# Taking the mean off the columns of w_ffn in place of centring h, and one instruction for the gated t

## The diff under test

The mean of a row of h times w equals the row times the column means of w, so the mean is taken off each column of w_ffn once: two matmuls with a constant matrix of 1/256 put the column means in every partition, and one VectorE instruction subtracts them from the plain w_ffn before it is split. The transposes then read x1. The load of w_ffn is issued before that of w_o. The exponentials of the gate go to SBUF in place of PSUM, and one instruction multiplies t by the reciprocal and the exponentials.

```diff
 # sync, step(T)
                 if T == 2:
+                    load_weight(4)
                     load_weight(5)
-                if T == 4:
-                    load_weight(4)
                 load_x(T)
 # gpsimd
+            pool.memset(share[:], 1.0 / DIM).then_inc(s_const, 1)
 # scalar, high_weights(n)
-                act.wait_ge(s_w[n], 16)
+                if n == W_FFN:
+                    act.wait_ge(s_wc, 1)
+                else:
+                    act.wait_ge(s_w[n], 16)
 # vector
+            def centre_ffn_weights():
+                dve.wait_ge(s_wmean, 1)
+                nc.vector.tensor_tensor(plain(W_FFN), plain(W_FFN), ps[:, B_O, 0:FFN_OUT].unsqueeze(1).to_broadcast([P, KC, FFN_OUT]), ALU.subtract).then_inc(s_wc, 1)
...
-            def centre_h(T):
-                if live(T):
-                    dve.wait_ge(s_hmv, done(T))
-                    if live(T - 2):
-                        dve.wait_ge(s_ht, done(T - 2))
-                    nc.vector.tensor_scalar(hc[:, T % 2], x1[:, T % DEEP], h_mv[:, T % DEEP, 0:1], None, ALU.subtract).then_inc(s_hc, 1)
...
-            def gate_share(T):
-                if live(T):
-                    dve.wait_ge(s_grd, done(T))
-                    nc.vector.tensor_tensor(gate[:, T % DEEP], g_exp, g_rden[:, T % DEEP].to_broadcast([P, EXPERTS]), ALU.mult).then_inc(s_gate, 1)
 # gate_t(T)
-                    nc.vector.tensor_tensor(tg[:, T % 2], ps[:, B_FFN, DIM:DIM + ER].rearrange("p (e r) -> p e r", e=EXPERTS),
-                                            gate[:, T % DEEP].unsqueeze(2).to_broadcast([P, EXPERTS, RANK]), ALU.mult).then_inc(s_tg, 1)
+                    nc.vector.scalar_tensor_tensor(tg[:, T % 2], ps[:, B_FFN, DIM:DIM + ER].rearrange("p (e r) -> p e r", e=EXPERTS), g_rden[:, T % DEEP],
+                                                   g_exp[:, T % DEEP].unsqueeze(2).to_broadcast([P, EXPERTS, RANK]), ALU.mult, ALU.mult).then_inc(s_tg, 1)
 # vector, step(T)
+                if T == 2:
+                    centre_ffn_weights()
                 norm_k(T - 2)
...
-                centre_h(T - 5)
...
-                gate_share(T - 6)
 # tensor
+            def mean_ffn_weights():
+                pe.wait_ge(s_w[W_FFN], 16)
+                for c in range(KC):
+                    last = nc.tensor.matmul(ps[:, B_O, 0:FFN_OUT], share[:], plain(W_FFN)[:, c], start=c == 0, stop=c == KC - 1)
+                last.then_inc(s_wmean, 1)
 # transpose_h(T)
-                pe.wait_ge(s_hc, done(T))
-                transpose_blocks(B_HT, hc[:, T % 2], KC).then_inc(s_ht, 1)
+                pe.wait_ge(s_x1, done(T))
+                transpose_blocks(B_HT, x1[:, T % DEEP], KC).then_inc(s_ht, 1)
 # tensor, step(T), before scores(T - 2, 3)
+                    if T == 2:
+                        pe.wait_ge(s_wc, 1)
 # tensor, step(T), behind transpose_x(T)
+                if T == 1:
+                    mean_ffn_weights()
```

More of the change, by code:

```diff
@@ L29 @@
 MASKED, HIGHEST = 1e30, 3e38
-CONSTANTS = 7
+CONSTANTS = 8
 WEIGHT_PARTS = KC + 5
@@ L105, in layer @@
         nw, qk_w = sb("nw", [P, 2]), sb("qk_w", [P, 1])
-        ident, bar_later, bar_earlier = sb("ident", [P, P]), sb("bar_later", [P, P]), sb("bar_earlier", [P, P])
+        ident, bar_later, bar_earlier, share = (sb(n, [P, P]) for n in ("ident", "bar_later", "bar_earlier", "share"))
         mask_band = sb("mask_band", [P, SPAN])
@@ L112, in layer @@
         x_stats, x_mv, x_ve, x_rstd = sb("x_stats", [P, DEEP, 6]), sb("x_mv", [P, DEEP, 2]), sb("x_ve", [P, DEEP, 1]), sb("x_rstd", [P, DEEP, 1])
-        xc, hc = sb("xc", [P, 2, DIM]), sb("hc", [P, 2, DIM])
+        xc = sb("xc", [P, 2, DIM])
         squares = sb("squares", [P, 2, HEADS + KV_HEADS, HD + 1])
@@ L130, in layer @@
         hT_h, hT_l = (sb(n, [P, 2, KC, P], F32R) for n in ("hT_h", "hT_l"))
-        g_negmax, g_den, g_rden, gate = sb("g_negmax", [P, DEEP, 1]), sb("g_den", [P, DEEP, 1]), sb("g_rden", [P, DEEP, 1]), sb("gate", [P, DEEP, EXPERTS])
+        g_negmax, g_den, g_rden, g_exp = sb("g_negmax", [P, DEEP, 1]), sb("g_den", [P, DEEP, 1]), sb("g_rden", [P, DEEP, 1]), sb("g_exp", [P, DEEP, EXPERTS])
         tg = sb("tg", [P, 2, EXPERTS, RANK])
@@ L144, in layer @@
         B_Y = 0
-        g_neg, g_exp = ps[:, B_FFN, FFN_OUT:FFN_OUT + 1], ps[:, B_FFN, FFN_OUT + EXPERTS:FFN_OUT + 2 * EXPERTS]
+        g_neg = ps[:, B_FFN, FFN_OUT:FFN_OUT + 1]
         s_w, s_nwl = [sem(f"weight{n}_loaded") for n in range(WEIGHT_PARTS)], sem("norm_weights_loaded")
-        s_const, s_mask, s_nw = (sem(n) for n in ("constants_set", "masks_set", "norm_product_set"))
+        s_const, s_mask, s_nw, s_wmean, s_wc = (sem(n) for n in ("constants_set", "masks_set", "norm_product_set", "ffn_means_done", "ffn_centred"))
         s_wh, s_wl = ([sem(f"weight{n}_{what}") for n in range(WEIGHT_PARTS)] for what in ("high", "low"))
@@ L161, in layer @@
         s_yh, s_yl = ([sem(f"yT{m}_{what}") for m in range(CHUNKS)] for what in ("high", "low"))
-        s_o, s_x1, s_hst, s_hmv, s_hc, s_hve, s_hrstd, s_ht, s_hth, s_htl = (sem(n) for n in ("o_projected", "x1_done", "h_stats_done", "h_mean_done", "h_centred", "h_var_done", "h_rstd_done", "h_transposed", "hT_high", "hT_low"))
-        s_ffn, s_gneg, s_gmax, s_gexp, s_grd, s_gate, s_tg, s_tt, s_tth, s_ttl, s_lv = (sem(n) for n in ("ffn_projected", "gate_raw_max_done", "gate_max_done", "gate_exp_done", "gate_rden_done", "gate_done", "t_gated", "t_transposed", "tgT_high", "tgT_low", "lora_added"))
+        s_o, s_x1, s_hst, s_hmv, s_hve, s_hrstd, s_ht, s_hth, s_htl = (sem(n) for n in ("o_projected", "x1_done", "h_stats_done", "h_mean_done", "h_var_done", "h_rstd_done", "h_transposed", "hT_high", "hT_low"))
+        s_ffn, s_gneg, s_gmax, s_gexp, s_grd, s_tg, s_tt, s_tth, s_ttl, s_lv = (sem(n) for n in ("ffn_projected", "gate_raw_max_done", "gate_max_done", "gate_exp_done", "gate_rden_done", "t_gated", "t_transposed", "tgT_high", "tgT_low", "lora_added"))
         s_ob, s_st = sem("out_ready"), [sem(f"out_stored{n}") for n in range(2)]
@@ L309, in _ @@
             pool.memset(minus_half[:], -0.5).then_inc(s_const, 1)
-            pool.wait_ge(s_const, 4)
+            pool.memset(share[:], 1.0 / DIM).then_inc(s_const, 1)
+            pool.wait_ge(s_const, 5)
             pool.affine_select(out=ident[:], in_=ident[:], compare_op=ALU.not_equal, fill=1.0, base=0,
@@ L454, in gate_exp @@
                     act.wait_ge(s_gmax, done(T))
-                    nc.scalar.activation(g_exp, ps[:, B_FFN, DIM + ER:FFN_OUT], ACT.Exp, bias=g_negmax[:, T % DEEP], scale=h_rstd[:, T % DEEP], accum_out=g_den[:, T % DEEP]).then_inc(s_gexp, 1)
+                    nc.scalar.activation(g_exp[:, T % DEEP], ps[:, B_FFN, DIM + ER:FFN_OUT], ACT.Exp, bias=g_negmax[:, T % DEEP], scale=h_rstd[:, T % DEEP], accum_out=g_den[:, T % DEEP]).then_inc(s_gexp, 1)
             def high_tg(T):
@@ L676, in gate_inverse, with gate_t @@
                     nc.vector.reciprocal(g_rden[:, T % DEEP], g_den[:, T % DEEP]).then_inc(s_grd, 1)
-            def gate_share(T):
+            def gate_t(T):
                 if live(T):
                     dve.wait_ge(s_grd, done(T))
-                    nc.vector.tensor_tensor(gate[:, T % DEEP], g_exp, g_rden[:, T % DEEP].to_broadcast([P, EXPERTS]), ALU.mult).then_inc(s_gate, 1)
-            def gate_t(T):
-                if live(T):
-                    dve.wait_ge(s_gate, done(T))
                     if live(T - 2):
                         dve.wait_ge(s_tt, done(T - 2))
-                    nc.vector.tensor_tensor(tg[:, T % 2], ps[:, B_FFN, DIM:DIM + ER].rearrange("p (e r) -> p e r", e=EXPERTS),
-                                            gate[:, T % DEEP].unsqueeze(2).to_broadcast([P, EXPERTS, RANK]), ALU.mult).then_inc(s_tg, 1)
+                    nc.vector.scalar_tensor_tensor(tg[:, T % 2], ps[:, B_FFN, DIM:DIM + ER].rearrange("p (e r) -> p e r", e=EXPERTS), g_rden[:, T % DEEP],
+                                                   g_exp[:, T % DEEP].unsqueeze(2).to_broadcast([P, EXPERTS, RANK]), ALU.mult, ALU.mult).then_inc(s_tg, 1)
             def low_tg(T):
```

## The computation

```python
x = x + attn(layernorm(x), wq, wk, wv, wo, q_norm_w, k_norm_w)   # sliding window of 128 keys, 16 heads of 64, 4 KV heads
h = layernorm(x)                                                 # (h - mean) / sqrt(var + eps)
gate = softmax(h @ gate_w.T)                                     # 8 experts
base = h @ weight.T
t    = einsum('nh,erh->ner', h, lora_U)                          # rank 16
out  = x + base + (1 / 16) * einsum('ne,eor,ner->no', gate, lora_V, t)
# x: (32, 512, 256) f32
```

## Baseline

| what | value |
|---|---|
| median of 3 runs | 316.51 us (316.13 to 316.68) |
| the profiled execution | 315.79 us, its span 313.9 us |
| TensorE matmul busy | 288.2 us (92%) |
| ScalarE busy | 243.0 us (77%) |
| VectorE busy | 213.8 us (68%) |
| GpSimd busy | 210.5 us (67%) |
| granted clock of TensorE, the eight cores | 0.981 to 0.996 |

### One profiled run, no edit

One profiled execution on the slowest core, in us unless ns is written; L12 is line 12 of the kernel. 1 busy time (PEld: TensorE's weight loads), 2 busy tenths in 40 slices (PEclk: granted clock), 3 DMA queues, 4 the chain that ended last, 5 costly groups with the idle time before them and its releaser, 6 DMA issues.

```text
span 313.9 us, 9112 instructions; the slowest of 8 cores (311.9 to 313.9 us)
## 1 busy us (share of the span) xinstructions
PE 288.2 (92%) x2848; PEld 252.6 (80%) x2848; DVE 213.8 (68%) x1010; ACT 243.0 (77%) x840; POOL 210.5 (67%) x253
## 2 busy tenths in 40 slices
PE   0488999999999999999999999999999999999853
PEld 0366778889898989898898989898998989899842
DVE  5568868576756767786757767686757757675542
ACT  3389999888978888888878888888878788795210
POOL 5077999868868585858777695858777795625000
PEclk9999999999999999999999999999999999999985
DMA  5931100101001020201011031101010010100000
GB/s 149 278 126 23 31 3 1 42 14 33 3 19 36 0 70 1 68 4 52 2 34 38 0 92 31 34 2 36 18 32 23 1 53 2 37 17 3 19 29 21
DMA packets 11567, 11.61 MB, mean 37 GB/s; under 512 B 1664, under 2 KB 10752, under 8 KB 11520
## 3 DMA queue, kind: packets, MB, share of 16 engines
q1 hardware_dynamic: 11520, 11.03, 12.1%
HBM read 5.25 MB, written 2.10 MB: 23 GB/s over the span
## 4 chain that ended last, share of the span: by engine, by line
PE 81%; POOL 5%; DVE 4%; issue 3%; DMA 2%; ACT 2%; SPq 1%; POOLq 0%; ACTq 0%
PE ps L774 14%; PE ps L776 13%; PE ps L775 13%; PE ps L819 10%; PE ps L852 10%; PE ps L828 8%; PE ps L780 8%; PE ps L860 3%; DMA w_plain<-w_qkv 2%; PE ps L837 2%; POOL q_r L267 2%; POOL soft L298 1%; ACT soft L416 1%; POOL q_raw L274 1%; DVE soft L597 1%
## 5 line engine op out<-in xcount | busy, mean ns | idle before, releaser
L416 ACT ACTIVATE soft<-soft,neg_max 128x160 f32<-128x160 f32 (+4 forms) x256 | 102.1, 409 | 9.6 <-DVE neg_max L597 9.6
L298 POOL TENSOR_TENSOR soft<-soft,rden 128x512 f32<-128x512 f32 x64 | 66.5, 1041 | 33.3 <-DVE rden L604 33.3
L597 DVE CUSTOM_DVE_ANT_0 soft<-ps,mask_band 128x160 f32<-128x160 f32 (+4 forms) x256 | 58.6, 299 | 18.8 <-PE ps L819 18.8
L267 POOL TENSOR_TENSOR q_r<-q_ms,minus_half 128x8 f32<-128x8 f32 x32 | 52.8, 1650 | 5.0 <-DVE q_ms L580 4.9
L416 ACT ACTIVATION_READ_ACCUMULATOR soft<-soft,neg_max 128x1 f32 x256 | 50.5, 197 | 0.0
L427 ACT ACTIVATE w_plain<-ps 128x512 f32<-128x512 f32 x64 | 37.7, 598 | 11.3 <-PE ps L828 11.3
L774 PE MATMUL ps<-wqkv_h,xT_h 128*128 128x512 f32 x96 | 41.6, 433 | 3.5 <-DVE xT_l L548 3.5
L774 PE MATMUL ps<-wo_h,yT_h 128*128 128x256 f32 x128 | 38.7, 303 | 0.9 <-DVE yT_l L627 0.9
L828 PE MATMUL ps<-ident,soft 128*128 128x128 f32 x256 | 38.5, 273 | 0.7 <-POOL soft L298 0.7
L819 PE MATMUL ps<-kT,qT 64*128 64x160 f32 (+4 forms) x512 | 38.0, 297 | 0.7 <-ACT kT L383 0.6
L776 PE MATMUL ps<-wqkv_l,xT_h 128*128 128x512 f32 x96 | 38.6, 402 | 0.0
(11 more groups left out here) (97 smaller groups left out, 646.3 us busy)
## 6 DMA issues: line engine op xcount, KB each, us to landing
v_skew<-v_own SPq DMA_DIRECT2D x28, 96.0 KB, 2.2
xs<-x SPq DMA_DIRECT2D x16, 128.0 KB, 3.0
out<-ob SPq DMA_DIRECT2D x16, 128.0 KB, 1.9
w_plain<-w_qkv SPq DMA_DIRECT2D x2, 512.0 KB, 8.1
w_plain<-w_o SPq DMA_DIRECT2D x1, 1024.0 KB, 13.1
v_skew<-v_own SPq DMA_DIRECT2D x28, 32.0 KB, 1.9
w_plain<-w_qkv SPq DMA_DIRECT2D x2, 256.0 KB, 4.0
w_plain<-w_ffn SPq DMA_DIRECT2D x1, 392.0 KB, 10.5
```

The source lines that it names most:

```text
L267: pool.tensor_tensor(q_r[:, T % DEEP, c], q_ms[:, T % DEEP, c], minus_half[:, 0:8], ALU.pow).then_inc(s_qr[n], 1)
L298: pool.tensor_tensor(chunk, chunk, rden[:, T % DEEP, g].unsqueeze(3).to_broadcast([P, 2, 2, P]), ALU.mult).then_inc(s_pn[g], 1)
L416: last = nc.scalar.activation(probs, probs, ACT.Exp, bias=neg_max[:, T % DEEP, g, half, i:i + 1], scale=-1.0, accum_out=den[:, T % DEEP, g ...
L597: last = nc.vector.tensor_tensor_reduce(soft_of(T, g, half)[:, SPAN * i + begin:SPAN * (i + 1)], ps[:, B_S[g][half], 2 * P * i + begin:2 * ...
```

## Expected

TensorE was taken to bound the kernel where most of the change acts, with a chain of gate instructions at the end. Sum: 316.5 - 0.3 (gate chain) + 0.2 (start) = 316.4 us, range 315.5 to 317.1.

## Measured

The edit hardly moved the run time (-0.36%).

| | before | after |
|---|---|---|
| median of the first comparison (6 runs each) | 316.3 us | 315.2 us (314.75 to 315.5) |
| the profiled execution, its span | 315.79 us, 313.9 us | 315.33 us, 313.5 us |
| TensorE / VectorE busy | 288.2 / 213.8 us | 289.2 / 203.7 us |

The ratio is 0.9964 with a 95% interval of 0.9951 to 0.9977: 1.1 us faster, 0.7 to 1.5.

The account below looks back on a forecast made before the run.

Parts of the forecast that it names:

- ends no wait of TensorE: Middle of the kernel: TensorE is always busy, so 12.7 us of busy time taken off VectorE was expected to gain nothing.
- beside this chain: End of the kernel: the centring of h is not in the chain of waits through the last two tiles' gate instructions.
- The gate chain in the tail: Last two tiles: one product less between reciprocal and product with t, 2 x 0.15 = 0.3 us back.
- The start: Start of the kernel: new matmuls, a VectorE pass and w_o landing later, booked as 0.2 us of loss (0 to 0.8).
- two new matmuls: Start, on TensorE: two matmuls of 392 columns, about 0.6 us estimated at the rate of the transposes.
- a pass of VectorE: Start: one VectorE pass of 784 columns, about 0.96 us like the low part's pass over the same columns.
- a later load of w_o: Start: w_ffn is loaded ahead, so w_o lands a little later and may hold ScalarE by some tenths.
- The wait of 1.19 us for GpSimd: Start: this wait, just behind the new matmuls, can hide their time.
- The strongest other side: Last stretch, clock 0.78: a gate chain 0.15 us shorter per tile might keep full clock, about 315.2 us; faster 0.27.
- the starting value: Whole kernel: 316.5 us, the time from which the forecast's sum starts.

## Review

### Why the prediction was wrong, and where it was right

The prediction was no change, 316.4 us; the kernel became faster, 315.2 us against 316.3 us. The cause is that two waits of TensorE near the end were shortened, and only one of them had been counted.

**That taking the centring off VectorE "ends no wait of TensorE": the step that failed.** It was argued from an average, TensorE full from 200 to 250 us at full clock. That holds for the stretch from tile 2 to tile 15, which takes 222.4 us before and after. It fails in the step behind it, the first in which no new tile is projected to q, k and v, so that TensorE's list is shorter: there it reached the transposes of the centred h of tile 12 about 0.39 us before VectorE was done. The list of TensorE's waits in the trace of before has two for the centred h, 0.23 us here and 1.03 us before the last tile's transposes. The longer one is worth nothing, as the prediction had it ("beside this chain"): without it TensorE waits 1.40 us in place of 0.32 us for the gated t just behind. The shorter one was the one that counted. With the centring written in a form that also sums its output, and nothing else changed, it vanished (8.57 to 8.18 us from the last transposes of k on all eight cores) and the kernel took 315.49 us instead of 316.31. With that and the merged gate instruction it took 315.29 us, the same as the changed kernel timed beside it, though h was still centred and w_ffn untouched. So the main cause is this wait, 0.39 us, with the gate chain's 0.28 us beside it.

**Why VectorE was late.** The 622 ns of the centring were a mean of sixteen between 352 and 1057 ns. The two shortest are in the tail, where GpSimd is idle. At tile 12 GpSimd's product of 1.04 us began 0.13 us ahead, and the centring ended 0.15 us after it; in the summing form, with GpSimd's product beside it in the same place, it took 0.48 us. The page "SBUF — State Buffer" of the Trainium skill, section "Who interferes with whom", says that VectorE in a two-port mode needs the port pair that it shares with GpSimd, and that whoever comes first holds the pair for the whole instruction and the other is blocked. By the same section `tensor_scalar` can enter such a mode, and the form which also writes out its accumulator can't. The trace agrees in the order and the size, with 1.06 us against 0.48 us. It doesn't show the port itself, and the centring ended only 0.15 us behind GpSimd, less than the 0.35 us it takes alone.

**The gate chain in the tail: right.** Predicted were 0.3 us back for two tiles, by one small product less between the reciprocal and the product with t. Each tile's stretch from the reciprocal to the end of the product with t went from 0.69 to 0.55 us, 0.28 us in all; with the merged instruction alone the kernel went from 316.31 to 315.91 us (ratio 0.9989).

**The start: right in sum, wrong in a size.** Booked were 0.2 us of loss for two new matmuls, a pass of VectorE and a later load of w_o. The start's work alone gave 316.42 us against 316.31 (ratio 1.0003), and a stretch longer by about 0.1 us. The two matmuls took 1.32 us, not 0.6: they were priced at the transposes' time per column, which each of their rows keeps (0.33 us for 392 columns), but each matmul shows as two rows and each transpose as one. The wait of 1.19 us for GpSimd in front of the next transposes hid nearly all of it, as forecast: from the transposes of x to those of q it is 1.58 us on the slowest core before and 1.53 us on that of after. The load of w_o was not late: issued at 6.14 us with 12.5 us to landing, it was there at 18.6 us, and ScalarE came for it at 20.05 us.

**The strongest other side named 315.2 us, for another reason.** It was that a shorter gate chain keeps TensorE's clock up through the last projections. The stretch from 290 to 314 us has a granted clock of 0.80 after and 0.78 before. Behind 308 us it is 0.50 in both, so the last projection still runs at the lower level of 1.2 GHz. In the repeated runs 44 of 384 core records before and 14 of 120 after have a mean granted clock of 0.99 or more, 11% and 12%. So the number was met by a mechanism that the prediction did not have.

**What stays open.** The stretches add up to about 0.7 us: 0.4 before the transposes of tile 12, 0.1 behind them, 0.3 in the tail, less 0.1 at the start. Taken off the 316.3 us of the comparison that is 315.6 us. Of the 0.8 us between it and the predicted 316.4 us, 0.5 is the failed step, 0.2 the starting value (316.5 us in the prediction) and 0.1 the start. So the failed step alone doesn't account for the whole miss: 315.6 us would still lie in the predicted range, from 315.5 us on. The mean span of the eight cores fell by 0.8 us over the repeated runs (313.1 to 312.3 us), the slowest core by 1.0 us. The 0.1 to 0.4 us that the stretches leave may be scatter of the slowest core's start or of the clock at the end; the intervals of the two comparisons, 0.7 to 1.5 and 0.6 to 1.3 us, can't tell. In the profiled executions the slowest core before had an earlier fall of the clock, 0.81 from 302 to 304 us where the slowest core after has 1.00, and took 12.95 us from the output of tile 13 on where three others took 12.57. But three of the eight cores exceed the usual value before and three after, so nothing shows that the change prevents it.

### What to carry to other kernels

An engine that is full on average can still wait at the places where its list gets shorter, so take the list of its waits stretch by stretch and price each one that the change touches by what the engine would wait for next: here one of 1.03 us was worth nothing and one of 0.39 us was the main gain. Where a group's mean lies well above its least duration, look up the longest ones and what another engine was doing then: the late instruction may not need less work but another form. And work taken from an engine that isn't the bottleneck is worth what it held up of the results that the bottleneck waited for, its own and those behind it.

### What the runs showed of the hardware

A subtraction of 128x256 f32 from SBUF to SBUF on VectorE took 352 ns with GpSimd idle and 1057 ns when it began 0.13 us behind a GpSimd product of 1.04 us; the form with a sum took 0.48 us beside the same GpSimd instruction (446 to 480 ns over sixteen, so it is slower than the plain form where GpSimd is idle) and 83 ns for reading the sum. A matmul of 392 columns with plain f32 operands took 0.66 us and shows as two rows, where one with the split operands has 0.18 us from one start to the next.
